# Attention scores of a two-layer cross-attention: four-head block-diagonal keys on the full array, or two heads per 64-row half

**Trace summary.** The page is one execution under the profiler, slowest core; times in us unless marked ns, Lnnn a source line. Parts: engine busy times, 40 slices in busy tenths (PEclk is TensorE's granted clock), DMA queues, the critical chain, the costliest instruction groups (busy, mean ns, idle before and its releaser), DMA issues.

```text
span 516.9 us, 7456 instructions
## 1 busy us (share of the span) xinstructions
PE 469.4 (91%) x2432; PEld 388.8 (75%) x2432; DVE 402.6 (78%) x596; ACT 226.0 (44%) x416; POOL 264.3 (51%) x188
## 2 busy tenths in 40 slices
PE   6999898999999998999899998999899998992790
PEld 6877686888878886888778886888688886882580
DVE  3975578569986999589886999599986998567457
ACT  5554265622563243622553244523462244395230
POOL 1321048525388245934487255933586266535744
PEclk9999999999999999999999999999999999996597
DMA  8996033000032004100033004100122000100202
GB/s 304 317 280 159 19 104 102 21 0 3 21 124 74 8 2 142 41 22 0 20 122 81 0 0 142 44 17 2 41 103 61 1 1 22 61 2 0 81 2 81
DMA packets 36252, 33.92 MB, mean 66 GB/s; under 512 B 22400, under 2 KB 22912, under 8 KB 36224
## 3 DMA queue, kind: packets, MB, share of 16 engines
q1 hardware_dynamic: 36224, 33.57, 21.4%
HBM read 20.98 MB, written 12.58 MB: 65 GB/s over the span
## 4 chain that ended last, share of the span: by engine, by line
PE 45%; DVE 37%; issue 10%; ACT 5%; DMA 1%; DVEq 1%; POOL 0%; ACTq 0%; SPq 0%; POOLq 0%
PE acc L343 16%; PE out_ps L343 12%; PE sc_ps L343 8%; DVE den L910 4%; DVE hf L823 4%; DVE s L893 4%; DVE mx L872 3%; DVE stats L925 3%; DVE r L923 3%; PE acc L379 3%; PE pT_ps L469 2%; ACT hf L630 2%; DVE act_s L827 2%; DVE rstd L948 2%; PE pT_ps L491 2%
## 5 line engine op out<-in xcount | busy, mean ns | idle before, releaser
L1131 POOL TENSOR_TENSOR s<-s,rden 128x1024 f32<-128x1024 f32 x32 | 67.0, 2094 | 74.9 <-DVE rden L912 65.2
L343 PE MATMUL acc<-x_s,w_s 128*128 128x512 f32 x384 | 95.1, 397 | 0.4 <-ACT hf L630 0.4
L343 PE MATMUL out_ps<-wo_s,act_s 128*128 128x512 f32 x360 | 91.7, 401 | 0.0
L343 PEld LDWEIGHTS acc<-x_s,w_s 128*128 128x128 f32 x384 | 70.4, 188 | 15.1 <-ACT hf L630 0.8
L1135 POOL TENSOR_TENSOR r<-r,bcast 128x512 f32<-128x512 f32 x32 | 41.3, 1303 | 70.5 <-ACT r L683 70.5
L343 PEld LDWEIGHTS out_ps<-wo_s,act_s 128*128 128x128 f32 x360 | 65.5, 188 | 13.7
L658 ACT ACTIVATE s<-s 128x1024 f32<-128x1024 f32 x29 | 30.7, 1060 | 70.1 <-DVE s L893 70.1
L343 PE MATMUL out_ps<-act_s,wq_s 128*128 128x512 f32 x192 | 49.4, 400 | 9.2 <-DVE act_s L827 9.2
L1139 POOL TENSOR_TENSOR r<-r,bcast 128x512 f32<-128x512 f32 x31 | 40.0, 1290 | 33.3 <-DVE r L953 29.7
L1125 POOL TENSOR_TENSOR act_s<-hf,act_s 128x512 fp32r<-128x512 f32 x24 | 31.2, 1302 | 41.9 <-ACT act_s L634 41.9
L343 PEld LDWEIGHTS sc_ps<-k_bd,q_s 128*128 128x128 f32 x360 | 46.4, 189 | 7.3 <-DVE s L893 5.5
(11 more groups left out here) (135 smaller groups left out, 804.6 us busy)
## 6 DMA issues: line engine op xcount, KB each, us to landing
xf<-xT SPq DMA_DIRECT2D x8, 1024.0 KB, 5.7
out<-r SPq DMA_DIRECT2D x32, 256.0 KB, 2.0
cw_b<-cw_scr SPq DMA_DIRECT2D x8, 256.0 KB, 4.0
hf<-w SPq DMA_DIRECT2D x1, 1024.0 KB, 6.4
hf<-wkT SPq DMA_DIRECT2D x1, 1024.0 KB, 10.7
r<-w SPq DMA_DIRECT2D x1, 1024.0 KB, 12.2
s<-wqT SPq DMA_DIRECT2D x1, 1024.0 KB, 14.2
cw_scr<-v_bd SPq DMA_DIRECT2D x4, 256.0 KB, 3.7
```

What stands on the lines that cost most here:

```text
L343: mm = pe.matmul(out_ap, stat(a, k), mov(b, k), start=first and k == ks[0] and j == 0, stop=last and k == ks[-1] and j == 2)
L1131: pool.tensor_tensor(p, p, rden[:, t, :].unsqueeze(2).to_broadcast((P, HEADS, KEYS)), ALU.mult).then_inc(p_norm, PART)
```

**Old kernel.**

- Median of three runs: 519.49 us (517.25 to 519.73)
- Span of the profiled execution: 516.9 us
- TensorE matmuls busy: 469.4 us, 91%, x2432
- TensorE weight loads busy: 388.8 us, 75%, x2432
- VectorE busy: 402.6 us, 78%
- ScalarE busy: 226.0 us, 44%
- GpSimd busy: 264.3 us, 51%
- Share of the chain that ended last: PE 45%, DVE 37%, issue 10%

**Task.**

```python
# x: (4, 1024, 512), ctx: (4, 64, 512)
def layer0(ctx, x, W, b):
    attn = softmax(einsum('bsd,btd->bst', x, ctx))
    ti = einsum('bst,btd->bsd', attn, ctx)
    return tanh(concatenate([x, ti], -1) @ W + b) + x

def layer1(x, ctx, Wq, bq, Wk, bk, Wv, bv, Wo, bo, gamma, beta):  # 16 heads of 32
    Q, K, V = heads(x @ Wq.T + bq), heads(ctx @ Wk.T + bk), heads(ctx @ Wv.T + bv)
    attn = softmax(einsum('bhqd,bhkd->bhqk', Q, K) / sqrt(32))    # 64 keys
    out = merge(einsum('bhqk,bhkd->bhqd', attn, V)) @ Wo.T + bo
    return layernorm(x + out) * gamma + beta
```

**Modification.** The keys of a chunk now lie in 128 columns instead of 256: heads 0 and 1 in rows 0 to 63, heads 2 and 3 in rows 64 to 127, each half with its own two-head diagonal. Scores are formed with products of 64 rows and 128 columns; the upper half of all four chunks writes the first PSUM bank, the lower half the second, and the two alternate. A tile has 24 products and not 12. Heads lie in another order in the score columns, so the attended products pick pair `a * CHUNKS + c`.

```diff
-        k_bd = sb("k_bd", [P, 2, CHUNKS, GROUP * KEYS], F32R)
+        k_bd = sb("k_bd", [P, 2, CHUNKS, 2 * KEYS], F32R)
...
-                        k_bd[rows_g, :, :, g * KEYS:(g + 1) * KEYS].rearrange("p l c n -> p (l c) n").bitcast(F32),
+                        k_bd[rows_g, :, :, (g % 2) * KEYS:(g % 2 + 1) * KEYS].rearrange("p l c n -> p (l c) n").bitcast(F32),
...
                 for g in range(CHUNKS):
-                    cols = slice(g % 2 * GROUP * KEYS, (g % 2 + 1) * GROUP * KEYS)
-                    mm = split_products(banks[g // 2][:, cols], lambda l, k: q_s[:, l, g, t * P:(t + 1) * P],
-                                        lambda l, k: k_bd[:, l, g, :], [0], True, True)
+                    for j, (x, y) in enumerate(((HI, HI), (HI, LO), (LO, HI))):
+                        for a in range(2):
+                            half = slice(a * 2 * HEAD_DIM, (a + 1) * 2 * HEAD_DIM)
+                            mm = pe.matmul(banks[a][:, g * P:(g + 1) * P], q_s[half, x, g, t * P:(t + 1) * P],
+                                           k_bd[half, y, g, :], start=j == 0, stop=j == 2)
                 mm.then_inc(scores, PART)
...
-                    mm = split_products(att_ps[c], lambda l, k: v_bd[:, l, c, a, :], lambda l, k: pT_s[:, l, 2 * c + a, :],
+                    mm = split_products(att_ps[c], lambda l, k: v_bd[:, l, c, a, :], lambda l, k: pT_s[:, l, a * CHUNKS + c, :],
```

**Effect.** About level: a run takes 0.41% more time than it did.

| | before | after |
|---|---|---|
| Median, 20 runs each | 519.0 us (517.25 to 520.55) | 520.79 us (519.39 to 523.7) |
| Ratio after to before | | 1.0041, 95% interval 1.0029 to 1.0053 |
| Span of the profiled execution | 516.9 us | 518.0 us |

The kernel became slower by 0.4%, clear of the noise, though within half a per cent. The forecast of 549 us was wrong, and its range of 501 to 560 us was so wide that it held a gain as well as a loss.

A forecast was written before the change was run, and what follows sets the result against it. The prediction took TensorE to bound the kernel. Queued loads add 1.14 us a tile, +36 us over 32 tiles; TensorE's waits absorb 6 us, leaving about +30 us on 519.0 us: 549 us, range 501 to 560.

The forecast's parts named there:

- A load takes at least 101 ns and 128 columns can't hide it: Score products on TensorE: a normal fp32r load occupies its path 53 + 48 = 101 ns or more, hidden by 256 columns only.
- The loads of the two halves queue behind one another: Tile scores on TensorE: 24 x 107 = 2.6 us a tile, 1.14 us more, +36 us over 32 tiles.
- the overlapping case: Tile scores: loads of the halves overlap, 12 pairs at about 107 to 119 ns, 1.3 to 1.43 us, nothing gained.
- TensorE bounds the kernel: Where the change acts, TensorE's matmuls are busy for 91% of the span, VectorE for 78%, the rest for half.
- the rival case of the prediction: Both halves fully side by side: 21 us leave TensorE's queue, some 5 return, about 503 us; faster by over 0.5%: 0.34.

The follow-up runs named there:

- the high-high products alone: Kernel after the change with only the high-high score products, 4 pairs a tile instead of 12; 520.34 us, ratio to before 1.0017.

**Why the prediction was wrong.**

The kernel went from 519.0 to 520.79 us, ratio 1.0041 (1.0029 to 1.0053). The prediction had been 549 us.

**The main cause.** Two things, each of which is enough to deny a gain. First, two half-array products run side by side, but a pair can come no faster than its weight loads of 128 columns, 111 ns from pair to pair inside a tile, and a tile pays 0.16 us more at its two ends, 124 ns a pair in all. The single 256-column product that the pair replaces took 119 ns, so a tile's scores went from 1.43 to 1.49 us. Second, a shorter score phase brings next to nothing in this kernel: with two thirds of the score products left out, 29 us less work for TensorE, the kernel still took 520.34 us.

**A load takes at least 101 ns and 128 columns can't hide it: right in its size, by a way that does not carry.** Full-row products of 128 columns came every 107 ns where the columns alone pass in 53, and loads of 96 columns instead of 128 brought the pair from 124 to 97 ns (from 111 to 84 inside a tile) with the moving columns as they were. The prediction had estimated it from the recorded lengths of loads, 188 ns for scores against 140 for a transpose that comes every 75 ns. But the transposes of the probabilities, whose loads are recorded with 146 ns in the mean, come every 0.87/8 = 109 ns in the same kernel, so the recorded length of a load does not tell how soon the next can follow; that the sum came out near was luck. The Trainium skill, in "TensorE: Matmul & The Clock Gate", section "LDWEIGHTS (loading the stationary operand)", has a load go with its columns divided by 1.2, whatever its rows; worked out from that, an estimate of 107 ns for 128 and 80 for 96. The trace agrees for the score loads within 4 ns, 111 and 84 ns inside a tile, and 111 ns for 128 rows as for a pair of 64; it does not for the four transposes at 75 ns, which load 128 columns each.

**The loads of the two halves queue behind one another: this is the step that failed.** It gave 24 x 107 = 2.6 us a tile, with 107 ns put for the 101 of its own estimate. The loads go in twos and a pair costs one load and its share of the tile's ends, 124 ns, so the tile took 1.49 us. Something near what the prediction described did occur when the twelve products of one half were put ahead of the twelve of the other: 112 ns each on one half, less where the halves meet, 2.43 us a tile, 539.9 us. The prediction had named the overlapping case, "nothing gained", as an alternative, at 1.3 to 1.43 us a tile, and gave it too little weight. No row of before held two products on different rows, so nothing in that trace could decide it. The same page of the Trainium skill, section "The mechanism", has loads overlap running products when their row groups differ, and products of different row groups start about 4 ns apart; by that the halves run together, and the trace agrees with the first starts falling in one 20 ns slice.

**TensorE bounds the kernel: wrong, and a second error that the first one hid.** It was read from 91% of busy time against VectorE's 78%. Loads of 96 queries took 10.6 us from TensorE and left the stretch from the first score product to the last block's at 393.8 us, against 393.4 before; leaving out two thirds of the products left it at 393.9. Taking 15 us from VectorE's maxima as well brought it to 384.8 us and the kernel from 520.34 to 509.46 us. The limit is a chain through both engines, TensorE's projections and attended products and then VectorE's softmax and normalization, with ScalarE in between. In the kernel before, only five of the 28 tiles ahead of the last block had their scores on it, 7.7 us, so little could be won there. VectorE's row of operations for a block, waits included, took 49.6 us before and 49.8 us with a third of the score products. TensorE's queue was nearly as long: with one half after the other, 30 us more work put 22 tiles' scores on the chain, and 22 x 0.94 = 21 us is near the 19.1 us that it cost. Less work only turned into waits, from 31.2 to 51.9 us. The clock does not explain it: over two blocks in which it was at full speed, the kernel with a third of the score products took 115.6 us, the one with all of them 115.4. So the rival case of the prediction, 503 us if the halves ran fully free, would by this have failed too: its 21 us are less than the 29 us that were taken away without a gain, and its 64 ns a pair came from no row.

**The small loss.** Scores cost 32 x 0.06 = 1.9 us more. Passing from full rows to halves and back costs too: the six products ahead of a tile's scores went from 1.49 to 1.57 us from start to start, and the four transposes behind them from 0.35 to 0.42 us. Both also show when one half's products precede the other's (1.58 and 0.42 us), so it goes with the change of rows and not with alternation. Inside a tile the pairs come a little sooner than the products did (111 against 119 ns), so the whole loss in TensorE's queue, some 32 x 0.21 = 6.7 us, lies in these passages and at the tile's own ends. In the trace TensorE's listed waits shrank from 35.3 to 31.2 us and took most of it up; 1.1 us was left in the span of the profiled executions, 1.0 of it ahead of the last block's scores, where the medians differ by 1.8 us. Where the remainder went was not traced, and how much each of the parts is worth was not run alone.

**What to carry to other kernels.**

Before halving a matmul's rows to use both halves of the array, compare its moving columns with its weight load. Here a pair could not go below one load of the 128 stationary columns, 111 ns, and entering and leaving the halves cost some 0.3 us a tile, so trading one 256-column product for two 128-column ones in parallel gained nothing; narrower loads did shorten it. If halves are used, alternate them: a product on one half alone costs 112 ns, as much as a pair on both.

A high busy share does not name the limit. Look first how many of the instructions to be shortened lie on the chain that ended last: here the scores of five tiles of 28. The cheap test is to leave work out: 29 us off TensorE changed nothing, then 15 us off VectorE gave 10.9, of which 9.1 lie in the middle of the kernel.

**What the runs showed of the hardware beyond the forecast.**

- Two products of 64 rows by 256 columns ran side by side in 135 ns a pair, 119 ns inside a tile, as the full-row products of 256 columns did. 107 ns of these are one product's columns passing, so both halves took in moving columns at the full rate at once.
- Products on one half alone followed each other in 112 ns, as those on full rows with as many columns (111 ns). Where twelve on one half were followed by twelve on the other, the loads around the change came every 64 ns.
- A tile whose scores run on halves pays at its ends: 0.16 us inside its 1.49 us, 0.08 us ahead of it and 0.07 us behind it. Twelve full-row products of 128 columns show no such cost (1.29 us, under 12 x 111 ns).
- TensorE's clock stayed at full speed from 60 to 450 us in the kernels before and after. With the high-high products alone it was 0.87 in four of the thirty stretches of 13 us there, and full in the others.
